# Two layer norms' roots in one GpSimd call, a first norm moved to GpSimd, and a bias taken out of a matmul group

## The chip, the cores and the metric

The kernel runs on one core of a Trainium2 chip. The metric is the time on the device in microseconds (us), the median of the runs shown. A core has five engines with a program each: TensorE (PE in the profile; its weight loads are listed as PEld), VectorE (DVE), ScalarE (ACT), GpSimd (POOL) and SyncE (SP, which here issues most DMAs). They meet at semaphores. TensorE reads SBUF and writes PSUM.

## The reference, cut to what matters

There are 64 graphs of 128 nodes with 128 features each. `adj` holds 0 or 1 here, and `relu(a + b)` below stands for a residual step.

```python
def reference(x, adj, ...):
    h = relu(layernorm(x))
    # _direction, summed over three sets of relations; only rel1 = [1] occurs in this adj
    hW   = h @ W_loop.T
    g    = hW @ Wg_loop.T
    vals = (hW + b_loop) * sigmoid(g + bg_loop)
    x    = x + relu((adj.T == 1) @ vals)
    h = relu(layernorm(x))
    f = h @ W_w.T + W_b
    q = f @ Q_w.T + Q_b
    k = f @ K_w.T + K_b
    e = leaky(q @ k.T / sqrt(128), 0.2)
    a = softmax(where(adj == 0, -1e9, e))
    return x + relu(a @ f)
```

## The kernel before, in words

The 64 graphs are worked in 16 groups of four (`PER` = 4), so most tiles are 128 x 512: nodes on the partitions, four graphs side by side. Products of weights alone are folded once at the start. For each group the steps are:

1. Layer 1. DVE takes mean and variance (`first_statistics`: `bn_stats`, `bn_aggr` into `mv`), POOL the root `rstd` (`first_deviation`: add EPS, then `pow` with -0.5), DVE the norm (`first_norm`, line 699, four instructions of 128 x 128). PE turns the result (`turn_first`, line 953), ACT does the relu (`relu_first`). PE forms both the half of h and the gate's argument (`gates`): per graph 128 columns of h and 128 of the gate, side by side in the two PSUM banks of `b_hg`. Each pair of graphs first gets a product of `spread` and `parts` that lays both biases into 512 columns (line 995), and then one product of 256 columns per graph is added (line 996). ACT takes the tanh of the gate's columns into `th`, DVE forms `vals = (th + 1) * h` straight from PSUM (`gated_values`, line 718), PE multiplies by the 0/1 matrix (`relational`, line 1006), DVE adds x (`residual`).
2. Layer 2. DVE takes the statistics, POOL the root and the negated mean (`second_deviation`) and the norm (`second_norm`, line 346, four of 128 x 128). PE turns it, ACT does the relu, PE forms `hW` in the same banks `b_hg` (`hw_product`, line 1022), DVE brings it to SBUF (`hw_to_sbuf`, line 738); PE forms v and the scores (`v_product`, `scores`), DVE the logits, ACT the exponentials, PE turns them (`turn_p`) and multiplies (`weighted`, line 1042), ACT scales (`attention`, line 442), and POOL adds x1 (`add_attention`, line 353). SP stores.

The order of each engine's work is written out by hand, in `sync_program`, `pool_program`, `scalar_program`, `vector_program` and `tensor_program`: groups in different stages are interleaved. A step waits on counts in `S[name]`, both for its data and for the buffer it will overwrite; `gates` and `hw_product` share `b_hg`, so each waits until the other's result has been read (`vals=`, `hwS=`). Most tiles have two buffers; x has 6, adj 4 and y 8. `keep_busy` issues products without use. The profile calls the tiles that take turns in one place `pool_of_tiles`.

At the end the sum of squares of adj shows whether it held anything but 0 and 1: `flag_rows` (DVE, lines 795 to 799), a product by PE (`turn_flag`, line 1084) and `flag_all`. The second program that such an adj would start is not run with these inputs.

At the start SP and ACT both issue loads: ACT half of x of group 0, the gate's two bias rows and the three score weights `W_w`, `Q_w`, `K_w`; SP the rest. `turn_score_weights` on PE (lines 1057 to 1062) needs the score weights.

Of the kernel before, what the change touches and what calls it, by code (L numbers as in the profile page):

```python
# [23 lines left out]
Y_RING = 8  # L24
LAST = GROUPS - 1
# [10 lines left out]
    "xn0_first h0_turned_first h0T_first hg_first tanh_first vals_first"  # L36
# [32 lines left out]
def build(nc, t, out):  # L69
# [4 lines left out]
    with ExitStack() as ctx:  # L74
# [30 lines left out]
        steep = sb("steep", [128, W])  # L105
        logits = [sb(f"logits{r}", [128, W]) for r in two]
# [6 lines left out]
        mv = [[sb(f"mv{k}_{r}", [128, PER, 2]) for r in two] for k in two]  # L113
        var_eps = [[sb(f"var_eps{k}_{r}", [128, PER]) for r in two] for k in two]
        rstd = [[sb(f"rstd{k}_{r}", [128, PER]) for r in two] for k in two]
        neg_mean = [sb(f"neg_mean{r}", [128, PER]) for r in two]
# [8 lines left out]
        minus_half = sb("minus_half", [128, PER])  # L125
# [58 lines left out]
        b_agg = bank("b_agg")  # L184
        hg_view = b_hg[:, :].rearrange("p (b k) -> p b k", b=PER)
# [68 lines left out]
        def load_gate_rows(engine):  # L254

            engine.wait_ge(rows_zeroed, 1)
            engine.dma_start(rows[0:96:32, 0:D], t["L0_gnn_b_loop"].to_broadcast([3, D])).then_inc(rows_in, 16)  # L257
            engine.dma_start(rows[0:96:32, D:2 * D], t["L0_gnn_bg_loop"].to_broadcast([3, D])).then_inc(rows_in, 16)
# [10 lines left out]
        def sync_program(sp, S):  # L269
            load_first_half(sp, S, 1)  # L270
            load_gate_weights(sp)
            load_x(sp, S, 1)
            load_score_biases(sp)
# [7 lines left out]
            load_x(sp, S, 5)  # L281
            load_adj(sp, S, 4)
            load_adj(sp, S, 5)
            load_x(sp, S, 6)
            load_x(sp, S, 7)
            load_x(sp, S, 8)
            load_x(sp, S, 9)
            load_adj(sp, S, 6)
            load_adj(sp, S, 7)
            load_x(sp, S, 10)  # L290
            load_x(sp, S, 11)
            load_adj(sp, S, 8)
            store(sp, S, 0)
            store(sp, S, 1)
            load_adj(sp, S, 9)
            load_x(sp, S, 12)
            store(sp, S, 2)
            load_adj(sp, S, 10)
            load_x(sp, S, 13)
            load_x(sp, S, 14)  # L300
            load_adj(sp, S, 11)
            store(sp, S, 3)
            load_adj(sp, S, 12)
            store(sp, S, 4)
            load_x(sp, S, 15)
            load_adj(sp, S, 13)
            store(sp, S, 5)
            store(sp, S, 6)
            load_adj(sp, S, 14)
# [13 lines left out]

        def first_deviation(pool, S, g):
            r = g % 2
            pool.wait_ge(S["stats0"], g + 1)
            wait(pool, S["xn0"], g - 1)
            pool.tensor_scalar(var_eps[0][r][:, :], mv[0][r][:, :, 1], EPS, 1.0, ALU.add, ALU.mult).then_inc(S["var_eps0"], 1)
            pool.wait_ge(S["var_eps0"], g + 1)
            pool.tensor_tensor(rstd[0][r][:, :], var_eps[0][r][:, :], minus_half[:, :], ALU.pow).then_inc(S["rstd0"], 1)  # L330

        def second_deviation(pool, S, g):
            r = g % 2
            pool.wait_ge(S["stats1"], g + 1)
            wait(pool, S["xn1"], g - 1)
            pool.tensor_scalar(neg_mean[r][:, :], mv[1][r][:, :, 0], -1.0, 0.0, ALU.mult, ALU.add)  # L336
            pool.tensor_scalar(var_eps[1][r][:, :], mv[1][r][:, :, 1], EPS, 1.0, ALU.add, ALU.mult).then_inc(S["var_eps1"], 1)
            pool.wait_ge(S["var_eps1"], g + 1)
            pool.tensor_tensor(rstd[1][r][:, :], var_eps[1][r][:, :], minus_half[:, :], ALU.pow).then_inc(S["rstd1"], 1)  # L339

        def second_norm(pool, S, g):
            r = g % 2
            pool.wait_ge(S["rstd1"], g + 1)
            wait(pool, S["h1_turned"], g - 1)
            for b in range(PER):
                ins = pool.tensor_scalar(graph(xn1[r], b), graph(x1[g % Y_RING], b), neg_mean[r][:, b:b + 1],  # L346
                                         rstd[1][r][:, b:b + 1], ALU.add, ALU.mult)
            ins.then_inc(S["xn1"], 1)
# [6 lines left out]
        def pool_program(pool, S):  # L355
# [3 lines left out]
            first_deviation(pool, S, 3)  # L359
            second_deviation(pool, S, 0)  # L360
            second_norm(pool, S, 0)
            first_deviation(pool, S, 4)
            second_deviation(pool, S, 1)
            second_norm(pool, S, 1)
            first_deviation(pool, S, 5)
            second_deviation(pool, S, 2)
            second_norm(pool, S, 2)
            second_deviation(pool, S, 3)
            first_deviation(pool, S, 6)
            second_norm(pool, S, 3)  # L370
            first_deviation(pool, S, 7)
            second_deviation(pool, S, 4)
            second_norm(pool, S, 4)
            first_deviation(pool, S, 8)
            first_deviation(pool, S, 9)
            add_attention(pool, S, 0)
            add_attention(pool, S, 1)
            second_deviation(pool, S, 5)
            second_norm(pool, S, 5)
            first_deviation(pool, S, 10)  # L380
            second_deviation(pool, S, 6)
            add_attention(pool, S, 2)
            second_norm(pool, S, 6)
            second_deviation(pool, S, 7)
            first_deviation(pool, S, 11)
            second_norm(pool, S, 7)
            second_deviation(pool, S, 8)
            second_norm(pool, S, 8)
            add_attention(pool, S, 3)
            add_attention(pool, S, 4)  # L390
            first_deviation(pool, S, 12)
            first_deviation(pool, S, 13)
            second_deviation(pool, S, 9)
            add_attention(pool, S, 5)
            second_norm(pool, S, 9)
            add_attention(pool, S, 6)
            second_deviation(pool, S, 10)
            second_norm(pool, S, 10)
            first_deviation(pool, S, 14)
            second_deviation(pool, S, 11)  # L400
            first_deviation(pool, S, 15)
            second_norm(pool, S, 11)
            add_attention(pool, S, 7)
            add_attention(pool, S, 8)
            second_deviation(pool, S, 12)
            second_norm(pool, S, 12)
            add_attention(pool, S, 9)
            second_deviation(pool, S, 13)
            second_norm(pool, S, 13)
            second_deviation(pool, S, 14)  # L410
            second_norm(pool, S, 14)
            second_deviation(pool, S, 15)
            add_attention(pool, S, 10)
# [68 lines left out]
        def gate_tanh(act, S, g, half=None):  # L482
# [4 lines left out]
            nc.scalar.activation(by_graph(th[g % 2])[:, two, :], hg_view[:, two, D:2 * D], ACT.Tanh, scale=0.5)\  # L487
# [11 lines left out]
        def fold_queries_keys(act):  # L499
            act.wait_ge(score_products_done, 2)  # L500
            nc.scalar.activation(A[:, :], b_pv[:, 0:D], ACT.Copy)
# [14 lines left out]
        def scalar_program(act, S):  # L516
            fold_gate_weights(act)
            fold_gate_product(act)
            one_hot(act, S, 0)
            relu_first(act, S, 0, half=0)  # L520
            relu_first(act, S, 0, half=1)
            mask(act, S, 0)
            gate_tanh(act, S, 0, half=0)
            mask(act, S, 1)
# [3 lines left out]
            one_hot(act, S, 1)  # L528
            one_hot(act, S, 2)
            gate_tanh(act, S, 1)  # L530
            relu_first(act, S, 2)
            gate_tanh(act, S, 2)
            fold_scores(act)
            relu_second(act, S, 0)
            relu_first(act, S, 3)
            v_to_sbuf(act, S, 0)
            one_hot(act, S, 3)
            gate_tanh(act, S, 3)
            one_hot(act, S, 4)
            relu_second(act, S, 1)  # L540
            relu_first(act, S, 4)
# [1080 lines left out]
```

## Time and profile before

| what | us |
|---|---|
| median of 3 runs (155.57, 156.00, 156.58) | 156.0 |
| the profiled execution | 154.03 |
| its span on the core | 152.2 |
| outside the span | 1.83 |

The page of the profile gives busy times by engine, the chain that ended last and the costliest groups of instructions. The trace behind it can be asked for the chain in order of time, for a timeline, and for the busy time of each engine in a stretch, with the clock that TensorE was granted there as a share of 2.4 GHz. The mean granted clock was 0.979.

### The profile page before, as it was taken

The page shows a single profiled execution, that of the slowest core. Times are in us where ns is not written, and L with a number is a line of the kernel's source. Part 1 is how long each engine was busy: PE and PEld are TensorE (multiplying, and loading weights), DVE is VectorE, ACT ScalarE, POOL GpSimd, SP SyncE. Part 2 cuts the span into 40 slices and gives each one's busy share as a digit, 9 for nine tenths or more (in the row PEclk, how much of TensorE's full clock was granted, in tenths as well). Part 3 has the DMA queues.
Part 4 walks back from the last instruction along what each step waited for, and adds up shares of the span by engine and source line. Part 5 has one row for each costly group of instructions (what it writes and reads, how often), then busy time and mean ns, then how long its engine had stood idle before and what let it go on. Part 6 is the DMA issues. An engine that isn't in the chain of part 4 may idle for free.

```text
span 152.2 us, 3498 instructions
## 1 busy us (share of the span) xinstructions
PE 142.3 (93%) x955; PEld 121.0 (80%) x955; DVE 120.5 (79%) x552; ACT 105.8 (70%) x291; POOL 90.8 (60%) x173
## 2 busy tenths in 40 slices
PE   6699999999999999999999999999999999979950
PEld 2377887888889888979799878888979797968830
DVE  0797999799998989998997999589756666698622
ACT  0646623676887866894969793978894967678871
POOL 8333385974808498934799395919756438183330
PEclk9978999999999999999999999999999999999996
DMA  3996402211221426051406522022220100022225
GB/s 112 269 297 168 125 20 69 69 37 36 73 81 59 126 82 187 22 167 42 125 19 179 163 61 86 0 69 69 69 78 26 46 0 4 0 68 70 69 73 144
DMA packets 26136, 13.16 MB, mean 86 GB/s; under 512 B 890, under 2 KB 26115, under 8 KB 26115
## 3 DMA queue, kind: packets, MB, share of 16 engines
q1 hardware_dynamic: 25398, 12.59, 29.2%
q10 hardware_dynamic: 716, 0.33, 0.8%
q8 instruction: 8, 0.13, 0.4%
q14 instruction: 14, 0.11, 0.2%
HBM read 8.72 MB, written 4.19 MB: 85 GB/s over the span
## 4 chain that ended last, share of the span: by engine, by line
PE 82%; DVE 6%; ACT 3%; issue 3%; ACTq 2%; DMA 2%; DVEq 0%
PE b_hg L996 19%; PE b_agg L1006 9%; PE b_e L1033 9%; PE b_hg L1022 8%; PE b_turn L953 8%; PE b_pv L1042 8%; PE b_v L1015 8%; PE b_hg L995 5%; PE b_v L953 4%; PE b_e L1031 2%; DMA K_w<-in_L_gnn_K_w 2%; ACT att L442 2%; DVE pool_of_tiles L699 2%; DVE steep L749 1%; ACTq L257 1%
## 5 line engine op out<-in xcount | busy, mean ns | idle before, releaser
L996 PE MATMUL b_hg<-w_hg,pool_of_tiles 128*128 128x256 f32 x128 | 33.8, 387 | 0.0
L680 DVE BATCH_NORM_STATS2 bn<-pool_of_tiles 128x6 f32<-128x128 f32 x128 | 27.4, 277 | 3.7 <-DMA pool_of_tiles<-in_x 3.5
L996 PEld LDWEIGHTS b_hg<-w_hg,pool_of_tiles 128*128 128x128 f32 x128 | 25.1, 196 | 5.3 <-issue 0.6
L346 POOL TENSOR_SCALAR pool_of_tiles<-pool_of_tiles,neg_mean,rstd 128x128 f32<-128x128 f32 x60 | 26.8, 459 | 1.1
L353 POOL TENSOR_TENSOR pool_of_tiles<-att,pool_of_tiles 128x512 f32<-128x512 f32 x15 | 19.1, 1281 | 8.8 <-ACT att L442 8.7
L478 ACT ACTIVATE p<-logits,neg_max 128x128 f32<-128x128 f32 x64 | 20.4, 393 | 4.0 <-DVE neg_max L755 4.0
L336 POOL TENSOR_SCALAR neg_mean<-mv 128x4 f32<-128x4 f32 x16 | 3.1, 193 | 31.1 <-DVE mv L684 30.8
L442 ACT ACTIVATE att<-b_pv,rinv 128x128 f32<-128x128 f32 x64 | 18.1, 372 | 1.7 <-DVE rinv L762 1.7
L487 ACT ACTIVATE th<-b_hg 128x512 f32<-128x512 f32 (+1 forms) x17 | 9.8, 577 | 13.1 <-PE b_hg L996 13.1
L699 DVE TENSOR_SCALAR pool_of_tiles<-pool_of_tiles,mv,rstd 128x128 f32<-128x128 f32 x64 | 18.7, 358 | 0.0
L1042 PE MATMUL b_pv<-hW,pT 128*128 128x129 f32 x128 | 17.2, 277 | 1.3 <-ACT pT L471 0.9
L1042 PEld LDWEIGHTS b_pv<-hW,pT 128*128 128x128 f32 x128 | 15.7, 191 | 2.9 <-issue 1.4
L1022 PE MATMUL b_hg<-w_hw,pool_of_tiles 128*128 128x130 f32 x128 | 17.2, 276 | 0.3 <-issue 0.3
L339 POOL TENSOR_TENSOR rstd<-var_eps,minus_half 128x4 f32<-128x4 f32 x16 | 16.4, 1025 | 1.3
L738 DVE TENSOR_TENSOR hW<-b_hg,hw_row 128x520 f32<-128x520 f32 (+1 forms) x17 | 11.3, 662 | 7.5 <-PE b_hg L1022 7.3
L1006 PE MATMUL b_agg<-vals,onehot 128*128 128x128 f32 x128 | 17.0, 275 | 0.1
L1033 PEld LDWEIGHTS b_e<-pool_of_tiles,vT 128*128 128x128 f32 x124 | 16.3, 192 | 1.0
L330 POOL TENSOR_TENSOR rstd<-var_eps,minus_half 128x4 f32<-128x4 f32 x16 | 16.3, 1017 | 1.3
L1006 PEld LDWEIGHTS b_agg<-vals,onehot 128*128 128x128 f32 x128 | 15.8, 192 | 1.4 <-issue 1.3
L1022 PEld LDWEIGHTS b_hg<-w_hw,pool_of_tiles 128*128 128x128 f32 x128 | 15.9, 191 | 1.1 <-issue 1.0
L1033 PE MATMUL b_e<-pool_of_tiles,vT 128*128 128x128 f32 x124 | 16.4, 275 | 0.0
L755 DVE CUSTOM_DVE_ANT_0 logits<-b_e,steep 128x128 f32<-128x128 f32 x62 | 14.4, 288 | 2.1
(124 smaller groups left out, 260.0 us busy)
## 6 DMA issues: line engine op xcount, KB each, us to landing
adj<-in_adj SPq DMA_DIRECT2D x16, 256.0 KB, 3.0
pool_of_tiles<-in_x SPq DMA_DIRECT2D x15, 256.0 KB, 3.0
out<-pool_of_tiles SPq DMA_DIRECT2D x15, 256.0 KB, 2.4
out<-pool_of_tiles SPq DMA_DIRECT2D x2, 128.0 KB, 2.3
pool_of_tiles<-in_x ACTq DMA_DIRECT2D x1, 128.0 KB, 2.7
pool_of_tiles<-in_x SPq DMA_DIRECT2D x1, 128.0 KB, 2.5
W_loop<-in_L_gnn_W_loop SPq DMA_DIRECT2D x1, 64.0 KB, 2.4
Wg_loop<-in_L_gnn_Wg_loop SPq DMA_DIRECT2D x1, 64.0 KB, 2.4
```

The source lines that it names most:

```text
L346: ins = pool.tensor_scalar(graph(xn1[r], b), graph(x1[g % Y_RING], b), neg_mean[r][:, b:b + 1], rstd[1][r][:, b:b + 1], ALU.add, ALU.mult)
L353: pool.tensor_tensor(x1[r][:, :], att[g % 2][:, :], x1[r][:, :], ALU.add).then_inc(S["y"], 1)
L442: ins = nc.scalar.activation(graph(att[r], b), pv_view[:, b, 0:D], ACT.Relu, scale=rinv[r][:, b:b + 1])
L478: ins = nc.scalar.activation(graph(p[r], b), graph(logits[r], b), ACT.Exp, bias=neg_max[r][:, b:b + 1], scale=-1.0)
L680: ins = nc.vector.bn_stats(bn[k][r][:, b, :], graph(tile, b))
L699: ins = nc.vector.tensor_scalar(graph(xn0[r], b), graph(x[g % X_RING], b), mv[0][r][:, b, 0:1], rstd[0][r][:, b:b + 1], ALU.subtract, ALU. ...
L953: ins = nc.tensor.transpose(graph(bank_, b), graph(tile, b), ident[:, :])
L996: ins = nc.tensor.matmul(hg_view[:, b, :], graph(h0T[g % 2], b), w_hg[:, :], start=False, stop=b % 2 == 1)
L1006: ins = nc.tensor.matmul(graph(b_agg, b), graph(onehot[g % 2], b), graph(vals[g % 2], b), start=True, stop=True)
L1022: ins = nc.tensor.matmul(hg_view[:, b, 0:HW_COLS], graph(h1T[g % 2], b), w_hw[:, :], start=True, stop=True)
L1033: ins = nc.tensor.matmul(graph(e, b), graph(vT[g % 2], b), graph(h1T[g % 2], b), start=False, stop=b == graphs_of(half)[-1])
L1042: ins = nc.tensor.matmul(pv_view[:, b, 0:D + 1], graph(pT[g % 2], b), hW[g % 2][:, b, 0:D + 1], start=True, stop=True)
```

## The change

- **Roots.** A new `both_deviations(g)` on POOL makes one add, one negation and one `pow` of 128 x 8 for the second norm of group g and the first norm of group g + 3, for g = 0 to 12. The old calls of 128 x 4 remain for the first norms of groups 0 to 2 and the second norms of groups 13 to 15.
- **First norm.** From group 3 on it runs on POOL (`first_norm_here`), with the negated mean added; groups 0 to 2 stay on DVE.
- **Biases.** From group 1 on (`gates_apart`), h lies in one bank and the gate in the other. h is four products of 128 columns without a bias, signalled by itself; the gate has one bias product of 512 columns and four products of 128. DVE adds h's bias from `gate_row` on the way to SBUF (`bias_h`), and `gated_values` reads `h_biased`. `gate_row` comes from one more product and one more ACT copy at the start. `hw_product` waits for `h_biased` and the tanh where it waited for `vals`.
- **Loads at the start.** The gate's own bias row and the score weights are issued by SP, the score biases by ACT. SP's later loads and stores are in another order.
- **Orders.** All five orders are written anew.

```diff
+AHEAD = 3
...
+        def both_deviations(pool, S, g):
+            r = g % 2
+            pool.wait_ge(S["stats1"], g + 1)
+            pool.wait_ge(S["stats0"], g + AHEAD + 1)
+            wait(pool, S["xn1"], g - 1)
+            wait(pool, S["xn0"], g + AHEAD - 1)
+            pool.tensor_scalar(variances[r][:, :, :], moments[r][:, :, :, 1], EPS, 1.0, ALU.add, ALU.mult)\
+                .then_inc(S["var_both"], 1)
+            pool.tensor_scalar(neg_means[r][:, :, :], moments[r][:, :, :, 0], -1.0, 0.0, ALU.mult, ALU.add)
+            pool.wait_ge(S["var_both"], g + 1)
+            pool.tensor_tensor(roots[r][:, :, :], variances[r][:, :, :],
+                               minus_half[:, :].rearrange("p (k b) -> p k b", k=2), ALU.pow).then_inc(S["rstd_both"], 1)
...
+        def first_norm_here(pool, S, g):
+            r = g % 2
+            m = (g + AHEAD) % 2
+            wait_for_first_root(pool, S, g)
+            wait(pool, S["h0_turned"], g - 1)
+            if g == AHEAD:
+                pool.wait_ge(S["xn0"], AHEAD)
+            for b in range(PER):
+                ins = pool.tensor_scalar(graph(xn0[r], b), graph(x[g % X_RING], b), neg_means[m][:, 0, b:b + 1],
+                                         rstd[0][m][:, b:b + 1], ALU.add, ALU.mult)
+            ins.then_inc(S["xn0"], 1)
...
-            nc.vector.scalar_tensor_tensor(by_graph(vals[g % 2])[:, two, :], by_graph(th[g % 2])[:, two, :], 1.0,
-                                           hg_view[:, two, 0:D], ALU.add, ALU.mult)\
+            wait(dve, S["h_biased"], g)
+            h = hg_view[:, two, 0:D] if g == 0 else by_graph(h_biased[g % 2])
+            nc.vector.scalar_tensor_tensor(by_graph(vals[g % 2])[:, two, :], by_graph(th[g % 2])[:, two, :], 1.0, h, ALU.add,
+                                           ALU.mult)\
                 .then_inc(S["vals_first" if first else "vals"], 1)
+
+        def bias_h(dve, S, g):
+            dve.wait_ge(S["h"], g)
+            dve.wait_ge(scores_folded, 1)
+            wait(dve, S["vals"], g - 1)
+            nc.vector.tensor_tensor(by_graph(h_biased[g % 2]), h_view[:, :, :],
+                                    gate_row[:, :].unsqueeze(1).to_broadcast([128, PER, D]), ALU.add)\
+                .then_inc(S["h_biased"], 1)
...
+        def gates_apart(pe, S, g, vals=0, hwS=0, h_biased=0, tanh=0):
+
+            pe.wait_ge(S["h0T"], g + 1)
...
+            for b in range(PER):
+                ins = nc.tensor.matmul(h_view[:, b, :], graph(h0T[g % 2], b), w_hg[:, 0:D], start=True, stop=True)
+            ins.then_inc(S["h"], 1)
+            nc.tensor.matmul(g_view[:, :, :], spread[:, :], parts[:, D:2 * D].unsqueeze(1).to_broadcast([128, PER, D]),
+                             start=True, stop=False)
+            for b in range(PER):
+                ins = nc.tensor.matmul(g_view[:, b, :], graph(h0T[g % 2], b), w_hg[:, D:2 * D], start=False, stop=b == PER - 1)
+            ins.then_inc(S["hg"], 1)
...
             gate_product(pe)
+            keep_busy(3)
+            turn_first(pe, S, 0, half=0)
             turn_score_weights(pe)
-            keep_busy(2)
-            turn_first(pe, S, 0, half=0)
             turn_first(pe, S, 0, half=1)
-            keep_busy(1)
```

POOL near the start, before: the last calls of `first_deviation(3)`, then the second root and norm of group 0, then the first root of group 4.

```order
L328 TENSOR_SCALAR var_eps_1<-mv_1 128x4
L330 TENSOR_TENSOR rstd_1<-var_eps_1,minus_half 128x4
L336 TENSOR_SCALAR neg_mean<-mv_0 128x4
L337 TENSOR_SCALAR var_eps_0<-mv_0 128x4
L339 TENSOR_TENSOR rstd_0<-var_eps_0,minus_half 128x4
L346 TENSOR_SCALAR pool_of_tiles<-pool_of_tiles,neg_mean,rstd_0 128x128 x4
L328 TENSOR_SCALAR var_eps_0<-mv_0 128x4
L330 TENSOR_TENSOR rstd_0<-var_eps_0,minus_half 128x4
```

The same place after: L395 is the second norm of group 0, L386 the first norm of group 3.

```order
L361 TENSOR_SCALAR variances<-moments 128x8
L363 TENSOR_SCALAR neg_means<-moments 128x8
L365 TENSOR_TENSOR roots<-variances,minus_half 128x8
L395 TENSOR_SCALAR pool_of_tiles<-pool_of_tiles,neg_means,roots 128x128 x4
L386 TENSOR_SCALAR pool_of_tiles<-pool_of_tiles,neg_means,roots 128x128 x4
```

The root of group 3's first norm no longer stands ahead of group 0's second statistics but with them, and its norm stands behind group 0's second norm.

PE around the gates of group 2, before: `gates(2)`, `relational(1)`, `turn_second(0)` (into `b_turn`), `turn_first(3)` (into `b_v`), `hw_product(0)`, `relational(2)`.

```order
L995 MATMUL b_hg<-parts,spread 128x512
L996 MATMUL b_hg<-w_hg,pool_of_tiles 128x256 x2
L995 MATMUL b_hg<-parts,spread 128x512
L996 MATMUL b_hg<-w_hg,pool_of_tiles 128x256 x2
L1006 MATMUL b_agg<-vals,onehot 128x128 x4
L953 MATMUL b_turn<-ident,pool_of_tiles 128x128 x4
L953 MATMUL b_v<-ident,pool_of_tiles 128x128 x4
L1022 MATMUL b_hg<-w_hw,pool_of_tiles 128x130 x4
L1006 MATMUL b_agg<-vals,onehot 128x128 x4
```

The same place after, where L1072 to L1077 are `gates_apart(2)`.

```order
L1072 MATMUL b_hg<-w_hg,pool_of_tiles 128x128 x4
L1074 MATMUL b_hg<-parts,spread 128x512
L1077 MATMUL b_hg<-w_hg,pool_of_tiles 128x128 x4
L1087 MATMUL b_agg<-vals,onehot 128x128 x4
L1018 MATMUL b_turn<-ident,pool_of_tiles 128x128 x4
L1087 MATMUL b_agg<-vals,onehot 128x128 x4
L1018 MATMUL b_v<-ident,pool_of_tiles 128x128 x4
L1105 MATMUL b_hg<-w_hw,pool_of_tiles 128x130 x4
```

One bias product is gone, and `relational(2)` stands ahead of `turn_first(3)`.

PE near the end, before: `weighted(12)`, `hw_product(14)`, `turn_flag`, `turn_p(13)`, `scores(14)`.

```order
L1042 MATMUL b_pv<-hW,pT 128x129 x4
L1022 MATMUL b_hg<-w_hw,pool_of_tiles 128x130 x4
L1084 MATMUL b_agg<-ident,over_row 1x128
L953 MATMUL b_turn<-ident,p 128x128 x4
L1031 MATMUL b_e<-masked,masker 128x512
```

The same place after.

```order
L1125 MATMUL b_pv<-hW,pT 128x129 x4
L1096 MATMUL b_v<-pool_of_tiles,w_v 128x512
L1105 MATMUL b_hg<-w_hw,pool_of_tiles 128x130 x4
L1018 MATMUL b_turn<-ident,p 128x128 x4
L1169 MATMUL b_agg<-ident,over_row 1x128
L1114 MATMUL b_e<-masked,masker 128x512
```

`turn_p(13)` has passed the product of the flag, and `v_product(14)` stands between the two.

## Rows read from the trace of the kernel before

**Rows 1.** The page's busy times: us, share of the span, instructions.

```profile
PE 142.3 (93%) x955; PEld 121.0 (80%) x955; DVE 120.5 (79%) x552; ACT 105.8 (70%) x291; POOL 90.8 (60%) x173
```

**Rows 2.** The page's chain that ended last, share of the span by engine.

```profile
PE 82%; DVE 6%; ACT 3%; issue 3%; ACTq 2%; DMA 2%; DVEq 0%
```

**Rows 3.** Windows: stretch, length; PE, PEld, DVE, ACT, POOL busy; granted clock, DMA, GB/s.

```profile
9.40:12.40 3.00, 3.00 (x10) 1.96 (x9) 2.93 (x20) 1.47 (x4) 1.61 (x4) 0.50 1.18 303
26.00:132.00 106.00, 105.73 (x736) 92.37 (x736) 88.79 (x407) 81.05 (x217) 70.17 (x128) 1.00 0.25 71
```

**Rows 4.** The chain in order of time, middle: start us, us, what.

```profile
26.86 0.22 PE b_hg L995
...
66.76 0.86 PE b_hg L996 x4
...
71.58 0.89 PE b_agg L1006 x8
...
74.88 0.86 PE b_hg L996 x4
```

**Rows 5.** Groups of POOL: out<-in, shapes, count, busy us, mean ns, idle before.

```profile
L346 POOL TENSOR_SCALAR pool_of_tiles<-pool_of_tiles,neg_mean,rstd 128x128 f32<-128x128 f32 x60 | 26.8, 459 | 1.1
L353 POOL TENSOR_TENSOR pool_of_tiles<-att,pool_of_tiles 128x512 f32<-128x512 f32 x15 | 19.1, 1281 | 8.8 <-ACT att L442 8.7
L339 POOL TENSOR_TENSOR rstd<-var_eps,minus_half 128x4 f32<-128x4 f32 x16 | 16.4, 1025 | 1.3
```

**Rows 6.** Groups of DVE, and one of ACT, forms kept apart.

```profile
L699 DVE TENSOR_SCALAR pool_of_tiles<-pool_of_tiles,mv,rstd 128x128 f32<-128x128 f32 x64 | 18.7, 358 | 0.0
...
L738 DVE TENSOR_TENSOR hW<-b_hg,hw_row 128x520 f32<-128x520 f32 x15 | 10.4, 693 | 6.3 <-PE b_hg L1022 6.2
...
L718 DVE SCALAR_TENSOR_TENSOR vals<-th,b_hg 128x512 f32<-128x512 f32 x15 | 10.2, 678 | 3.7 <-ACT th L487 3.6
...
L487 ACT ACTIVATE th<-b_hg 128x512 f32<-128x512 f32 x15 | 9.0, 603 | 11.4 <-PE b_hg L996 11.4
```

**Rows 7.** Timeline from 18 us, POOL and DVE: start us, us, instruction, idle before.

```profile
18.89 0.19 POOL L336 TENSOR_SCALAR neg_mean<-mv 128x4 f32<-128x4 f32 x1 [1.74 <-DVE mv L684]
...
19.29 1.11 DVE L699 TENSOR_SCALAR pool_of_tiles<-pool_of_tiles,mv,rstd 128x128 f32<-128x128 f32 x4
19.42 1.07 POOL L339 TENSOR_TENSOR rstd<-var_eps,minus_half 128x4 f32<-128x4 f32 x1
...
20.60 1.75 POOL L346 TENSOR_SCALAR pool_of_tiles<-pool_of_tiles,neg_mean,rstd 128x128 f32<-128x128 f32 x4
```

**Rows 8.** Timelines at 88 us and, of POOL and DVE, near the end.

```profile
88.14 1.41 POOL L353 TENSOR_TENSOR pool_of_tiles<-att,pool_of_tiles 128x512 f32<-128x512 f32 x1
...
88.43 1.97 DVE L699 TENSOR_SCALAR pool_of_tiles<-pool_of_tiles,mv,rstd 128x128 f32<-128x128 f32 x4
...
133.78 2.51 POOL L353 TENSOR_TENSOR pool_of_tiles<-att,pool_of_tiles 128x512 f32<-128x512 f32 x2
...
135.15 1.17 DVE L797 TENSOR_SCALAR over<-counted 128x16 f32<-128x16 f32 x1
```

**Rows 9.** The chain in order of time, start of the program.

```profile
4.24 3.09 DMA K_w<-in_L_gnn_K_w
...
9.86 0.43 PE b_hg L958
10.28 0.43 PE b_hg L995
10.71 1.71 PE b_hg L996 x4
...
23.24 0.44 PE b_v L953 x4
```

**Rows 10.** Timeline of PE near the end: start us, us, instruction, idle before.

```profile
136.58 0.27 PE L1084 MATMUL b_agg<-ident,over_row 128*1 128x128 f32 x1 [0.86 <-DVE over_row L799]
...
139.12 1.13 PE L1042 MATMUL b_pv<-hW,pT 128*128 128x129 f32 x8 [0.27 <-ACT att L442]
```

More of the change, by code:

```diff
@@ L105, in build @@
         steep = sb("steep", [128, W])
+        h_biased = [sb(f"h_biased{r}", [128, W]) for r in two]
+        gate_row = sb("gate_row", [128, D])
         logits = [sb(f"logits{r}", [128, W]) for r in two]
@@ L676, in statistics @@
             r = g % 2
+            m = (g + AHEAD) % 2 if k == 0 else r
             for b in range(PER):
@@ L1169, in tensor_program @@
             turn_second(pe, S, 7, pT=6)
             scores(pe, S, 6)
+            hw_product(pe, S, 7, h_biased=9, tanh=10)
             v_product(pe, S, 7, h0T=11)
+            weighted(pe, S, 5)
             relational(pe, S, 9)
-            hw_product(pe, S, 7, vals=10)
+            turn_p(pe, S, 6, h1T=8)
+            gates_apart(pe, S, 10, hwS=8)
+            turn_second(pe, S, 8, pT=7)
             scores(pe, S, 7)
-            turn_p(pe, S, 6, h1T=8)
-            gates(pe, S, 10, hwS=8)
@@ L1202, in tensor_program @@
             scores(pe, S, 10)
             turn_first(pe, S, 14, vT=11)
-            turn_second(pe, S, 11, pT=10)
-            gates(pe, S, 13, hwS=11)
+            weighted(pe, S, 9)
+            relational(pe, S, 13)
+            hw_product(pe, S, 11, h_biased=13, tanh=14)
             v_product(pe, S, 11, h0T=15)
             turn_p(pe, S, 10, h1T=12)
-            weighted(pe, S, 9)
-            hw_product(pe, S, 11, vals=14)
+            gates_apart(pe, S, 14, hwS=12)
+            turn_second(pe, S, 12, pT=11)
@@ L1210, in tensor_program @@
             scores(pe, S, 11)
-            relational(pe, S, 13)
             turn_first(pe, S, 15, vT=12)
-            turn_second(pe, S, 12, pT=11)
-            gates(pe, S, 14, hwS=12)
+            hw_product(pe, S, 12, h_biased=14, tanh=15)
+            relational(pe, S, 14)
+            weighted(pe, S, 10)
+            turn_p(pe, S, 11, h1T=13)
             v_product(pe, S, 12, h0T=16)
-            turn_p(pe, S, 11, h1T=13)
-            weighted(pe, S, 10)
-            hw_product(pe, S, 12, vals=15)
@@ L1219, in tensor_program @@
-            relational(pe, S, 14)
+            gates_apart(pe, S, 15, hwS=13)
+            turn_second(pe, S, 13, pT=12)
             scores(pe, S, 12)
-            turn_second(pe, S, 13, pT=12)
-            gates(pe, S, 15, hwS=13)
             v_product(pe, S, 13, vT=13)
+            relational(pe, S, 15)
             weighted(pe, S, 11)
-            relational(pe, S, 15)
+            hw_product(pe, S, 13, h_biased=15, tanh=16)
             turn_p(pe, S, 12, h1T=14)
-            hw_product(pe, S, 13, vals=16)
+            scores(pe, S, 13)
```

509 lines of the change are left out of this document (269 added, 240 removed).

## The prediction

> **What bounds the kernel now.** I read the chain that ended last first: 82% of it is PE [rows 2]. Then the windows: from 26 to 132 us PE is busy 105.73 of 106 us at a granted clock of 1.00, the 2.4 GHz level, while DVE works 88.79 and POOL 70.17 us there [rows 3]. So in the middle only less work for PE, or a new wait of PE, moves the time. In the chain in order of time, the gates of one group follow those of the group before after 8.12 us (66.76 to 74.88) [rows 4]. DVE is busy 120.5 us of the span and POOL 90.8 [rows 1]: both have room on average, and their work counts only where PE waits for it, at the start and the end. The sum is made against the profiled execution, 154.03 us, which is 1.97 below the median of 156.0; I add the difference to the median.
>
> **PE's products.** A group's gates now take two bias products of 0.22 and two pairs of 256-column products of 0.86: 2.16 us [rows 4]. After, eight products of 128 columns, whose price is that of line 1006, 0.89 for four graphs: 2 x 0.89 + 0.22 = 2.00 us. That is 0.16 less in each of groups 1 to 15, all of it on the path: **-2.4**. Line 1006 takes another weight tile per graph too, so its row has the reloads in it. The one product and one copy more for `gate_row` are about 0.1 at the start, inside the next term's bounds.
>
> **GpSimd's work.** What goes: 13 roots of about 1.03 and their adds of 0.19, 15.9 us [rows 5, 7]. What comes: 13 first norms of 4 x 0.459 = 1.84, 23.9 us [rows 5]. How long a `pow` of eight columns takes, no row shows. The low end is the price of a call, 1.03: an add of 512 columns takes 1.28 and one of 4 columns 0.19, so columns add little there [rows 5, 7]. The high end is by columns: 1.03 less 0.19 is 0.84 for four columns, so 1.86. I take the low end, since the only POOL rows that differ in columns grow so slowly, and keep the other as a rival. A group then needs 0.53 (18.89 to 19.42) + 1.18 (19.42 to 20.60) + 2 x 1.84 + 1.28 = 6.67 us, or 7.51 by columns, against PE's new period of 8.12 - 0.16 = 7.96 [rows 4, 5, 7]. It fits either way, and POOL ends near 99 us busy, or near 110.
>
> **VectorE's work.** 13 of 16 first norms go, 18.7 x 13 / 16 = 15.2 us; 15 `bias_h` come, priced by the 520-column add from PSUM at 0.69: 10.3 us [rows 6]. DVE falls to about 115 us. I cost this at nothing: PE covers it (rows 3 show DVE with 17 us free in 106). If the cover were gone, one late `bias_h` would cost its 0.69 once, since PE needs `h_biased` before `hw_product`.
>
> **Collisions of the two.** Undisturbed, DVE's four norm instructions took 1.11 us [rows 7]; under an add of POOL at 88.14, which took 1.41 where the mean is 1.28, the same four took 1.97 [rows 5, 8]. The one-column flag step at 135.15 took 1.17 and ended with POOL's two adds, at 136.32 against 136.29 [rows 8]. So the two engines hold each other up, by an instruction's length. The change takes most DVE norms away, but `vals` now reads two tiles from SBUF, where one of its inputs was in PSUM.
> The Trainium skill (SBUF — State Buffer, Who interferes with whom) says that a DVE instruction with two SBUF inputs contends with a GpSimd instruction that reads SBUF and that the later one is blocked for the whole instruction, which speaks against this change; the rows at 88 and 135 us agree with a block, but none shows it for `vals`. By that rule each `vals` could wait up to one add, 1.28 us.
> Where would it bite? After the gates of group 12 PE has `turn_first`, `scores` and `turn_second` to do, 0.44 + (0.22 + 0.89) + 0.44 = 1.99 us, before `relational(12)`; the tanh (0.60), `vals` (0.68) and three hand-offs of 0.11 (as from 20.49 to 20.60 on POOL) take 1.61 [rows 4, 6, 7, 9]. The other groups have 2.4 us or more by the same rows. So 0.38 us of cover stand at the tightest place, and I take **+0.2** in all, from 0 up to the 2.4 of the second rival.
>
> **The start.** PE's gates of group 0 begin at 10.28, right behind a product without use of 0.43 from 9.86, which no longer stands there [rows 9]. The weights that gate the chain move from ACT's queue (issue of `K_w` at 4.24, landing 3.09 later) to the eighth place of SP's queue, which I estimate at half a microsecond later, but PE now turns the first half ahead of them [rows 9]. I take **-0.4**, from 0 (the later weights eat it) to -0.7. The stretch from 9.4 to 12.4 runs at a granted clock of 0.50, the 1.2 GHz level, and the first four gates products take 1.71 where they take 0.86 later [rows 3, 4, 9]; if the clock rises one such step sooner or later, that is 0.86 either way.
>
> **PE waits for GpSimd at the start.** Group 3's first norm was made by DVE at 19.29 [rows 7], long before PE turned it at 23.24 [rows 9]. Now it stands behind the root from 18.89 (to 20.60) and group 0's second norm: 20.60 + 2 x 1.84 = 24.28, with 0.1 for the hand-off 24.4. PE would come to it at 23.24 - 0.32 (two shorter gates) + 0.89 (`relational(2)` is now ahead) = 23.8. That is a wait of 0.6. For group 4 the same count has POOL done at about 30.2 and PE there at 30.1: 0.1. **+0.7**; both shift with the start. By columns 0.84 more for group 3 and 0.2 for group 4.
>
> **The end.** PE stood before the flag's product until 136.58, waiting for the step that POOL's adds held, and only then turned p of group 13, whose `weighted` began at 139.12 [rows 8, 10]. Now `turn_p(13)` goes first, and of the 0.86 that PE was idle ahead of the flag's product most is filled; the last norm's first half goes ahead of the flag on DVE. What is late next is ACT's scaling of group 12 and the last group's scores. I take **-0.7**, from 0 (the scaling is as late as before) to -1.0.
>
> The sum: -2.4 + 0.2 - 0.4 + 0.7 - 0.7 = -2.6. The profiled execution goes to 151.4, the median to **153.4 us**. SP's new order and the earlier places of loads cost nothing as long as x stands six groups deep; a load that came late would show as a wait of DVE's statistics.
>
> **Rivals.**
> 1. *The eight-column root is priced by columns* (1.86), PE stays the bound. For it: 0.84 of the 1.03 is over what a plain instruction of this size takes [rows 5, 7]. Against: nothing but the slow growth of the add. 153.4 + 0.84 + 0.2 = 154.4.
> 2. *`vals` is held by POOL* so that PE waits at `relational` in every group and the 0.16 goes. For it: the rows at 88 and 135 us. Against: PE has 1.99 us or more there, so the hold must exceed 0.38, and most POOL instructions are norms of 0.46 [rows 5]. -0.4 + 0.7 - 0.7 = -0.4, with the 2.4 and the 0.2 gone: 155.6.
> 3. *Slower: GpSimd becomes the bound.* Its need by columns is 7.51; the add grown to 1.41 (+0.13) and a hold of one `vals` of 0.68 per group make 8.32 [rows 6, 8]. It decides from 7.96 on: PE then waits for norms, 0.36 in each of 13 groups, 4.7, and the later root's 1.04 at the start: 153.4 + 5.7 = 159.1. Against it: it needs both the high price and a hold in every group, and POOL has 30% free in the middle [rows 3].
> 4. *The gates are no shorter:* twice as many products could lose 10 ns each, 16 x 10 = 0.16 per group. Then 153.4 + 2.4 = 155.8. Against it: line 1006's row.
>
> **How the numbers follow.** The forecast has 0.50, rival 1 0.22, rival 2 0.13, rival 3 0.10, rival 4 0.05. A change of 1% (1.56 us) is about what a measurement of this kernel can tell from none: faster means below 154.44. The forecast's own range is 153.4 with the start to -0.7, the tail to -1.0, the collisions and PE's wait to 0 (151.6 at the very best, so some 152.0), and up to 154.5 with the tail at 0 and the start at -0.1. Faster: 0.47 of the forecast and 0.11 of rival 1, 0.58. Same: 0.03 + 0.11 + rival 2's 0.12 + 0.04 of rival 4, 0.30. Slower: rival 3 and 0.02 from the edges of 2 and 4, 0.12. The range 152.0 to 156.6 takes in all but rival 3, and some 0.08 at both edges.
>
> **What would show it.** In the changed kernel's page: the root of 128 x 8 at 1.03 or 1.86; line 1072 and line 1077 at 0.89 each and one bias product a group; gates 7.96 apart; POOL near 99 or 110, DVE near 115; a wait of about 0.6 before `turn_first(3)`; `vals` at 0.68 away from POOL's adds and longer under them; the flag's product no longer in the chain. I am wrong if PE shows waits in the middle named after POOL's norms or DVE's `vals`, or if the gates' products take over 0.95 for eight.

## The result, and the profile after

The changed kernel takes **150.83 us** (median of 5, 150.53 to 152.41), the kernel before 156.0 in the same comparison (5 executions, 154.31 to 157.07). The ratio is 0.974, with a 95% interval of 0.969 to 0.979. Measured again later, it was 150.69 against 155.92, ratio 0.968 (0.964 to 0.972). I had forecast 153.4, between 152.0 and 156.6: the direction was right, the gain of 2.6 us only half of the 5.2 that came, and the time lies below my range. The ratios leave out executions more than 1.5% above the fastest of their kernel, which in some comparisons below are most of those of the kernel before, so the text there compares medians of all executions.

The profiled executions differ by much less than the medians: 154.03 us before and 152.41 after, 1.62. The first is short for its kernel, the second the longest of five. That was the first sign of where the prediction failed: what varies from execution to execution is itself a cost, and in the changed kernel most executions do not pay it.

Page of the changed kernel: busy times [rows 1] and the chain by engine [rows 2].

```profile
PE 141.2 (94%) x1062; PEld 125.1 (83%) x1062; DVE 115.4 (77%) x515; ACT 107.4 (71%) x292; POOL 108.4 (72%) x199
...
PE 84%; DVE 3%; ACT 3%; POOL 2%; DMA 2%; issue 2%; SPq 1%; ACTq 0%; DVEq 0%
```

DVE has 5 us less and POOL 18 more than before, and PE is the bound still. The windows of the changed kernel, with the columns of [rows 3], and the gates of two groups in its chain, as [rows 4]:

```profile
26.00:132.00 106.00, 105.78 (x844) 97.35 (x843) 86.82 (x383) 83.73 (x221) 89.96 (x159) 1.00 0.27 76
```

```profile
82.79 0.89 PE b_hg L1072 x8
83.68 0.21 PE b_hg L1074
83.90 0.89 PE b_hg L1077 x8
...
90.75 0.89 PE b_hg L1072 x8
```

A group's gates take 0.89 + 0.21 + 0.89 = 1.99 us and follow each other after 7.96, as forecast (2.00 and 7.96). Groups of POOL, then of DVE [rows 5, 6]:

```profile
L395 POOL TENSOR_SCALAR pool_of_tiles<-pool_of_tiles,neg_means,roots 128x128 f32<-128x128 f32 x60 | 27.6, 473 | 0.5
...
L386 POOL TENSOR_SCALAR pool_of_tiles<-pool_of_tiles,neg_means,roots 128x128 f32<-128x128 f32 x52 | 24.5, 484 | 0.5
L365 POOL TENSOR_TENSOR roots<-variances,minus_half 128x8 f32<-128x8 f32 x13 | 21.4, 1643 | 0.0
```

```profile
L773 DVE SCALAR_TENSOR_TENSOR vals<-th,h_biased 128x512 f32<-128x512 f32 x15 | 10.6, 703 | 3.9 <-ACT th L537 3.6
...
L781 DVE TENSOR_TENSOR h_biased<-b_hg,gate_row 128x512 f32<-128x512 f32 x15 | 10.0, 669 | 1.1 <-PE b_hg L1072 1.1
```

The root of eight columns takes 1.64 us, nearer to my price by columns (1.86) than to the price of a call (1.03) that I chose. `vals` grew from 0.678 to 0.703 us, 15 x 0.025 = 0.4 in all. What PE waits for in the changed kernel (us in total, times, longest):

```profile
PE b_pv L1125 <- ACT pT L520: 0.9, 1, 0.9
PE b_agg L1087 <- DVE pool_of_tiles L789: 0.7, 1, 0.7
...
PE b_v L1018 <- POOL pool_of_tiles L386: 0.2, 1, 0.2
```

The first is the last group's end, as before. The second is `relational(2)`, ready to start at 23.21 and held to 23.88 by the residual of group 1; the third is `turn_first(4)` at 31.31, which waits for POOL's norm. The wait for the flag's step [rows 10] is gone.

### The profile page after: what moved, and what is told of

It is laid out like the page before. It is cut to its first block, busy times and chain, and to the rows that moved or that the text cites. A ratio compares the mean times of both kernels' runs of the same rounds, so it can differ in the third digit from the quotient of the medians.

```text
span 150.6 us, 3720 instructions
## 1 busy us (share of the span) xinstructions
PE 141.2 (94%) x1062; PEld 125.1 (83%) x1062; DVE 115.4 (77%) x515; ACT 107.4 (71%) x292; POOL 108.4 (72%) x199
## 4 chain that ended last, share of the span: by engine, by line
PE 84%; DVE 3%; ACT 3%; POOL 2%; DMA 2%; issue 2%; SPq 1%; ACTq 0%; DVEq 0%
PE b_hg L1105 10%; PE b_pv L1125 9%; PE b_hg L1072 9%; PE b_e L1116 9%; PE b_agg L1087 8%; PE b_v L1096 8%; PE b_hg L1077 8%; PE b_turn L1018 8%; PE b_v L1018 5%; PE b_e L1114 2%; PE b_hg L1074 2%; DMA Wg_loop<-in_L_gnn_Wg_loop 2%; POOL pool_of_tiles L386 1%; PE b_hg L1061 1%; PE b_hg L1023 1%
## 5 line engine op out<-in xcount | busy, mean ns | idle before, releaser
L395 POOL TENSOR_SCALAR pool_of_tiles<-pool_of_tiles,neg_means,roots 128x128 f32<-128x128 f32 x60 | 27.6, 473 | 0.5
L386 POOL TENSOR_SCALAR pool_of_tiles<-pool_of_tiles,neg_means,roots 128x128 f32<-128x128 f32 x52 | 24.5, 484 | 0.5
L365 POOL TENSOR_TENSOR roots<-variances,minus_half 128x8 f32<-128x8 f32 x13 | 21.4, 1643 | 0.0
L1072 PEld LDWEIGHTS b_hg<-w_hg,pool_of_tiles 128*128 128x128 f32 x120 | 14.7, 192 | 2.2 <-issue 1.7
L1072 PE MATMUL b_hg<-w_hg,pool_of_tiles 128*128 128x128 f32 x120 | 16.1, 277 | 0.2 <-ACT pool_of_tiles L476 0.2
L1077 PEld LDWEIGHTS b_hg<-w_hg,pool_of_tiles 128*128 128x128 f32 x120 | 15.8, 192 | 0.6
L1096 PE MATMUL b_v<-pool_of_tiles,w_v 128*128 128x512 f32 (+1 forms) x32 | 16.1, 584 | 0.0
```

What stands on the lines that cost most here:

```text
L365: pool.tensor_tensor(roots[r][:, :, :], variances[r][:, :, :], minus_half[:, :].rearrange("p (k b) -> p k b", k=2), ALU.pow).then_inc(S["r ...
L386: ins = pool.tensor_scalar(graph(xn0[r], b), graph(x[g % X_RING], b), neg_means[m][:, 0, b:b + 1], rstd[0][m][:, b:b + 1], ALU.add, ALU.mult)
L1072: ins = nc.tensor.matmul(h_view[:, b, :], graph(h0T[g % 2], b), w_hg[:, 0:D], start=True, stop=True)
L1077: ins = nc.tensor.matmul(g_view[:, b, :], graph(h0T[g % 2], b), w_hg[:, D:2 * D], start=False, stop=b == PER - 1)
L1096: nc.tensor.matmul(out_bank[:, c], w_v[:, :], h1T[g % 2][:, c], start=True, stop=True).then_inc(S["v"], 1)
```

## Experiments

### The start

Four runs shared a chip with 23 executions of before (median 155.41): before once more, before with the new start alone, the changed kernel with the old start, and before with the gates apart (below). The changed kernel itself was measured again on another chip (150.69); distances from it are taken from that median.

> The kernel before, unchanged, for a second profile. Start theory (most of what the prediction missed was lost by the old start in most executions, which the profiled execution at 154.03 happened not to lose): the median stays near 156.0, and in a profile near the median the gates of group 0 begin at 11.5 to 12.5 us instead of 10.28, the middle being the same (gates 8.12 apart). Order theory (the missing part lies in the middle and the end): the gates of group 0 begin at 10.3 again and the time between them or after group 15 is longer by some 2 us.

Measured: 155.95 (12 executions, 154.61 to 156.57); the profiled one took 156.13. The start of its chain, as [rows 9]:

```profile
4.24 4.04 DMA K_w<-in_L_gnn_K_w
...
8.32 0.48 PE b_pv L1057
...
10.59 0.97 PE b_hg L958 x2
...
12.84 0.43 PE b_hg L995
13.26 1.47 PE b_hg L996 x4
```

`K_w` lands 0.95 later than in the profile on which I predicted, and the gates of group 0 begin at 12.84, 2.56 later. Only 0.95 of that is the wait itself. The windows of this run, with the columns of [rows 3], tell the rest:

```profile
6.00:8.00 2.00, 0.49 (x2) 0.30 (x2) 1.85 (x6) 0.82 (x5) 0.38 (x1) 0.88 1.05 309
8.00:10.00 2.00, 1.68 (x7) 1.35 (x8) 1.97 (x12) 0.72 (x2) 0.00 (x0) 0.50 1.15 304
10.00:12.00 2.00, 2.00 (x9) 1.51 (x10) 1.47 (x10) 0.00 (x0) 1.20 (x2) 0.50 1.11 287
12.00:14.00 2.00, 2.00 (x7) 1.35 (x7) 1.55 (x9) 1.47 (x4) 1.20 (x2) 0.50 0.49 124
```

PE works 0.49 of the 2 us from 6 to 8 while it waits for the score weights; then the granted clock is 0.50, the 1.2 GHz level, until after 14 us, and the products there cost twice as much (0.97 for the two of line 958 that cost 0.54 in the first profile, where the granted clock was still 1.00):

```profile
8.68 0.54 PE b_hg L958 x2
```

In that first profile PE stood only 0.4 us for `K_w` (it landed at 7.33), and the low stretch came later, the one in [rows 3].

> The kernel before with the changed start alone: the gate's row and the score weights on SP, the score biases on ACT, PE's, ACT's and DVE's start order as in the changed kernel. Start theory: 2 to 3 us below before, 153 to 154. Order theory: as I predicted this part, 0 to 0.7 below before, 155.3 to 156.

```diff
             load_first_half(sp, S, 1)
+            load_gate_row(sp, 1)
             load_gate_weights(sp)
             load_x(sp, S, 1)
-            load_score_biases(sp)
+            load_score_weights(sp)
...
             gate_product(pe)
-            turn_score_weights(pe)
-            keep_busy(2)
+            keep_busy(3)
             turn_first(pe, S, 0, half=0)
+            turn_score_weights(pe)
             turn_first(pe, S, 0, half=1)
-            keep_busy(1)
```

Measured: 152.62 (152.19 to 153.53), 2.8 below before, ratio 0.984 (0.979 to 0.989). ACT's and DVE's orders at the start move with it. The start alone is worth more than half of the whole change, and the title does not name it.

> The changed kernel with the start of before (loads and start orders). Start theory: 2 to 3 us above the changed kernel, 153 to 154, and spread over 2 us as before is. Order theory: 0 to 0.7 above it, 150.8 to 151.5.

The edit is that of the run above, backwards, in the changed kernel. Measured: 154.57 (152.81 to 155.19), 3.9 above the changed kernel. Both fit the start theory. Whether it is the clock or the order, the next three tell.

> The kernel before with six more products without use between the gate's product and the score weights, where PE stood idle for K_w (0.44 us in the first profile, 1.39 in the second, 155.95 us): PE gets 1.28 us more of work and nothing else changes. Clock theory (what the old start loses is the 1.2 GHz level that follows PE's idling): no granted clock of 0.50 between 7 and 15 us, and the median falls by 1 to 2 us, to 154 to 155. If the old start loses by the place of the score weights in the orders and queues alone, it stays at 155.9 or gets longer by up to 1.3.

```diff
             gate_product(pe)
+            keep_busy(6)
             turn_score_weights(pe)
```

Measured: 154.24 (153.89 to 156.19) beside 155.76 for before: 1.28 us of products without use more (the filler below), and 1.5 us less time at the median. It makes no execution shorter than before's shortest (153.12, and the ratio is 1.005, 0.998 to 1.011); it makes the long ones rarer: 13 of before's 17 took over 155.2, 4 of 12 here. Its windows, where the second profile of before was at 0.50:

```profile
6.00:8.00 2.00, 1.55 (x8) 0.95 (x9) 1.87 (x6) 1.00 (x6) 0.26 (x1) 1.00 1.06 316
8.00:10.00 2.00, 2.00 (x16) 1.55 (x14) 1.97 (x13) 0.56 (x2) 0.07 (x1) 1.00 1.09 298
10.00:12.00 2.00, 1.87 (x11) 1.26 (x10) 1.97 (x13) 1.44 (x5) 1.33 (x3) 1.00 1.20 295
```

Its executions fall into two groups, eight from 153.9 to 154.7 and four from 155.7 to 156.2, at the same mean clocks; what parts them is open. The recorded mean clock does not order before's own executions either: in the comparisons here 30 of 80 at 0.987 to 0.990 took 155.1 to 156.2, longer than the 16 at 0.976 to 0.979 (153.9 to 154.8). So the low clock that the windows show is one loss of the old start, and it may not be the only one.

> The changed kernel without its three products without use between the gate's product and the turn of group 0: PE then stands idle for some 1.5 us there and has 0.64 us less to do; no other step moves. Clock theory: stretches at a granted clock of 0.50 come back after that idle time, and the median rises by 1 to 3 us, to 152 to 154. Order theory (the new start gains by its order): 150.7 or below.

```diff
             gate_product(pe)
-            keep_busy(3)
             turn_first(pe, S, 0, half=0)
```

Measured: 152.42 (151.72 to 155.1), 1.7 above the changed kernel with less for PE to do. Its windows:

```profile
6.00:8.00 2.00, 1.05 (x7) 0.83 (x7) 1.93 (x7) 0.35 (x3) 0.15 (x1) 1.00 0.86 248
8.00:10.00 2.00, 2.00 (x12) 1.71 (x11) 1.92 (x12) 1.46 (x5) 0.74 (x2) 0.74 1.01 287
10.00:12.00 2.00, 2.00 (x6) 1.37 (x6) 1.97 (x13) 1.02 (x3) 1.69 (x3) 0.50 1.09 309
```

PE works 1.05 of 2 us, and the 0.50 is back, around the gates of group 0.

> The changed kernel with the start of before (154.57) and six more products without use where PE waits for K_w. Clock theory: as much is won back as in the kernel before (1.5 us), 152.8 to 153.3, and the rest of the 3.9 between the two starts is their order (the score weights ahead of group 0). If the old start's loss is the order alone: 154.6 or more.

The edit is the `keep_busy(6)` of above, in the changed kernel with the old start. Measured: 152.22 (151.35 to 153.93), 2.35 below the same kernel without the filler. Here too two of the six took 153.9, at the same mean clock. So of the 3.9 between the two starts about 2.35 go with PE's idle time and the low clock behind it. The rest, 1.5, goes with the order: the first 256-column products of group 0's gates start at 10.86 in this run's timeline of PE, and at 9.60 in the changed kernel's second profile, both at full speed, 1.26 apart:

```profile
10.86 1.02 PE L1060 MATMUL b_hg<-w_hg,pool_of_tiles 128*128 128x256 f32 x4
```

The order is worth about as much in the kernel before (154.24 with the filler, 152.62 with the new start, 1.62 apart, on two chips). So the start is worth more in the changed kernel by the part that the filler wins back, 2.35 against 1.5; why that part differs is open.

> The changed kernel, unchanged, beside the others and for a second profile. Start theory, after the first four runs: the old start lets PE stand idle for the score weights, and the products around the first gates then run at the 1.2 GHz level; with the new start this is rare. So the median is 150.8, its runs lie within 0.5 us but for a few, and a profile near the median has the gates of group 0 begin near 9.5 us at full speed, where the first profile had 11.0 after products at half speed. Rival (the new start gains by its order alone, whatever the clock): the gates of group 0 begin at 11.0 again.

Measured: 150.69 (150.56 to 150.76). PE's timeline at the start of that second profile:

```profile
6.08 0.81 PE L1023 MATMUL b_hg<-spread 128*128 128x512 bf16 x3
...
9.38 0.38 PE L1060 MATMUL b_hg<-parts,spread 128*128 128x512 bf16 x1
9.60 1.03 PE L1061 MATMUL b_hg<-w_hg,pool_of_tiles 128*128 128x256 f32 x4
```

In the first profile of the changed kernel the same three products took 1.49, half the speed, and the gates products started at 11.02, 1.42 later. That execution was 1.73 us longer than this one.

### The parts

The separate gates in the kernel before, then the changed kernel with one part undone each.

> The kernel before with h and the gate apart, one bias product for the gate and h's bias added by DVE; DVE keeps all first norms. If PE alone counts, 15 x 0.16 = 2.4 below before, 153.6, with gates 7.96 apart. If DVE, which then has about 131 us of work, holds PE up, some of it is gone: 154.5 to 157, with waits of PE named after DVE.

```diff
-            gates(pe, S, 3, hwS=1)
+            gates_apart(pe, S, 3, hwS=1)
...
+            bias_h(dve, S, 3)
             gated_values(dve, S, 3)
```

Measured: 160.08 (158.78 to 160.9), 4.7 **above** before. PE has 2.4 us less to do and waits, most of all for `vals`; from 26 to 132 us it works 101.58 of the 106, where it works 105.73 before:

```profile
26.00:132.00 106.00, 101.58 (x788) 92.60 (x800) 96.09 (x412) 78.08 (x207) 69.86 (x124) 1.00 0.25 73
```

```profile
PE b_hg L1068 <- DVE vals L725: 2.0, 3, 0.8
PE b_agg L1052 <- issue: 1.4, 4, 0.7
```

> The changed kernel with the first norms of groups 3 to 15 back on DVE, the common roots kept. If moving the norm is what makes room for bias_h (the kernel before with the gates apart alone took 160.1, 4.7 above before), DVE is again the bound: 5 to 7 above the changed kernel, 156 to 158, with PE's waits named after DVE. If the common root and the orders alone made the room, it stays within 1 of it, below 152.

```diff
-            first_norm_here(pool, S, 4)
...
+            first_norm(dve, S, 4)
             second_statistics(dve, S, 2)
```

Measured: 156.87 (155.05 to 157.06), 6.2 above the changed kernel. DVE is busy 83.43 of the 95 us from 35 to 130, and PE works 91.54 of them, not 95.00 (first row this run, second the changed kernel's first profile):

```profile
35.00:130.00 95.00, 91.54 (x715) 83.89 (x714) 83.43 (x367) 70.54 (x184) 56.33 (x90) 0.98 0.26 73
...
35.00:130.00 95.00, 95.00 (x766) 88.16 (x765) 77.43 (x343) 75.38 (x200) 79.75 (x140) 1.00 0.27 76
```

PE's longest wait is for a norm on DVE; in the stretch from 35 to 70, in which it lies, the mean granted clock is 0.95:

```profile
PE b_v L1018 <- DVE pool_of_tiles L739: 2.4, 2, 2.2
```

Both figures, 4.7 and 6.2, hold for one order of DVE each; no other place for the norms or for `bias_h` was tried.

> The changed kernel with h and the gate joined again, both biases by two products a group, no bias_h. By my term for PE's products: 15 x 0.16 = 2.4 above the changed kernel, 153.2, gates' products 2.16 a group. If the separate gates gained nothing beyond what the orders did: 150.8 to 151.3.

```diff
-            gates_apart(pe, S, 3, hwS=1)
+            gates(pe, S, 3, hwS=1)
...
-            bias_h(dve, S, 3)
             gated_values(dve, S, 3)
```

Measured: 154.08, 3.4 above the changed kernel. Four of its six executions, 154.00 to 154.37, have a mean clock of 0.977 to 0.980; the two at 0.992 and 0.997 took 152.91 and 152.98, which is 2.2 to 2.3 above. That is near the products' 2.4, but other things are in it: in the profile the gates are 8.12 apart again, PE waits 1.0 for `vals` ahead of group 2's gates, where the changed kernel does not wait, and the last store's issue is 0.8 shorter than in the changed kernel's second profile. The other four have a lower mean clock; none of them was profiled.

> The changed kernel with the common root of 128 x 8 (1.64 us in its trace) made as two of 128 x 4 (1.02 each): 0.4 us more of POOL per group for 13 groups, 5.2 in all. If POOL has room in the middle (it works 79 of 95 us there) only the groups at the start are later, by 0.4 to 0.8: 151.1 to 151.5. If POOL is next to be the bound: above 153.

```diff
-            pool.tensor_tensor(roots[r][:, :, :], variances[r][:, :, :],
-                               minus_half[:, :].rearrange("p (k b) -> p k b", k=2), ALU.pow).then_inc(S["rstd_both"], 1)
+            pool.tensor_tensor(roots[r][:, 1, :], variances[r][:, 1, :], minus_half[:, 0:PER], ALU.pow)
+            pool.tensor_tensor(roots[r][:, 0, :], variances[r][:, 0, :], minus_half[:, 0:PER], ALU.pow)\
+                .then_inc(S["rstd_both"], 1)
```

Measured: 151.5 (150.9 to 151.82), 0.8 above the changed kernel for 5 us more on POOL. POOL has room; what is left is the start of the pipeline, where PE waits 0.8 for a second norm in this run's profile.

> The changed kernel with group 3 as before: its root by itself ahead of group 0's second root, its first norm on DVE. If PE's waits and late steps around 22 to 32 us come from POOL's queue (root 1.64, norm 1.75, norm 2.2), as my term of +0.7 says, it is 0.4 to 0.9 below the changed kernel, 149.9 to 150.4. If they come from the gated values and the residual of groups 1 and 2 on DVE, it stays the same or gets longer by the 1.1 of that norm on DVE.

```diff
-            both_deviations(pool, S, 0)
+            first_deviation(pool, S, 3)
+            second_deviation(pool, S, 0)
             second_norm(pool, S, 0)
-            first_norm_here(pool, S, 3)
...
             gated_values(dve, S, 1)
+            first_norm(dve, S, 3)
```

Measured: 151.05 (150.65 to 151.44), 0.35 above. A shorter POOL queue there gains nothing: `relational` still waits 0.7 for DVE's residual, and a new wait of 0.4 stands at `turn_second`.

> The changed kernel with the flag's steps where they stood before: the product of the flag ahead of turn_p(13), the flag's rows ahead of the last norm on DVE, the last root ahead of POOL's add 10. By my term for the end it is 0.7 (0 to 1.0) above the changed kernel, 151.4; if the waits that are left there end at the same time anyway, 150.7.

```diff
-            turn_p(pe, S, 13, h1T=15)
             turn_flag(pe, S)
+            turn_p(pe, S, 13, h1T=15)
```

Measured: 151.3 (150.5 to 151.56), 0.6 above. PE's waits have 0.4 for the flag's rows and 0.3 for ACT's scaling back. The executions overlap with the changed kernel's, but the profiles agree: from the scores at 128.23 to the last `weighted` at 143.19 this run needs 14.96 us, and the changed kernel's second profile 14.28 for the same steps (128.56 to 142.84), 0.68 less. A wait of 0.8 for a second norm, early at 21.8, is not the flag's.

> A try at a faster version: the changed kernel with DVE's first norm of group 0's first half ahead of the last two steps of folding the bias rows (0.31 and 0.42). In its second profile PE stood 0.76 us before turning that half, waiting for the norm at 7.00, whose root was ready at 6.37. If that wait is the start of the chain, 0.4 to 0.7 below the changed kernel, 150.0 to 150.3; if the weights or the rows are late next, 150.7.

```diff
             first_norm(dve, S, 0, half=0)
+            fold_gate_rows_end(dve)
             first_norm(dve, S, 0, half=1)
```

Measured: 150.46 (149.96 to 151.06), 0.2 below the changed kernel: inconclusive. PE's wait of 0.76 is gone, in part because the three products without use ahead of it took 1.17 here and 0.81 there. But in this run's timeline the score weights are turned at 8.03, 0.05 behind the landing of `K_w`, and the gates begin at 9.54, no earlier than the 9.38 above: the weights are late next.

## Why the prediction was right and wrong

- **The step that failed is the start.** I put it at -0.4, from 0 to -0.7, with the clock as 0.86 either way. It is worth 2.8 us in the kernel before and 3.9 in the changed one, and filler put in and taken out moves the time by 1.5 to 2.35 of it. I had seen the stretch at 0.50 and priced it as a chance, not as a loss that the old start brings about: PE stands for `K_w`, and the clock falls behind that. And I read it in a short execution. The sum then went wrong a second time: I added the 1.97 between the profiled execution and the median as a constant, when a loss that varies is what the change mostly takes away. Without that constant the forecast is 151.4, 0.6 from the 150.83 measured, so most of the miss stands there.
- **PE's products**: right, 1.99 us a group and 7.96 apart; undoing them costs 2.2 to 2.3, with the other changes named there.
- **VectorE at nothing**: right for the whole change, wrong in its reason. I wrote that a late `bias_h` would cost its 0.69 once if the cover were gone. Without the norm's move it costs 4.7, and with the norm put back 6.2. The 17 free us in 106 were no cover; as I read the waits for `vals` and for norms, that is because DVE's steps stand in one order ahead of PE's. The norm's move is what lets the shorter gates count.
- **GpSimd**: the price of the root was wrong (1.64), as in rival 1, but not its time. PE works 95.00 of the 95 us from 35 to 130, so rival 3 is out too. POOL's 108.4 us are near the 110 of the other end.
- **Collisions**: the +0.2 was about right in size, but both engines pay. Of the 15 `vals`, 13 took 0.66 to 0.70 and two took 0.87: those two began 0.11 and 0.12 behind an instruction of POOL's norm. And the norm's instruction that comes due while `vals` runs takes about 0.9, where the others take 0.45:

```profile
47.54 0.45 POOL L395 TENSOR_SCALAR pool_of_tiles<-pool_of_tiles,neg_means,roots 128x128 f32<-128x128 f32 x1
...
47.66 0.87 DVE L773 SCALAR_TENSOR_TENSOR vals<-th,h_biased 128x512 f32<-128x512 f32 x1 [0.70 <-ACT th L537]
...
47.97 0.88 POOL L395 TENSOR_SCALAR pool_of_tiles<-pool_of_tiles,neg_means,roots 128x128 f32<-128x128 f32 x1
...
63.25 2.20 POOL L395 TENSOR_SCALAR pool_of_tiles<-pool_of_tiles,neg_means,roots 128x128 f32<-128x128 f32 x4
...
63.57 0.69 DVE L773 SCALAR_TENSOR_TENSOR vals<-th,h_biased 128x512 f32<-128x512 f32 x1 [0.35 <-ACT th L537]
```

  So a norm with `vals` in it takes 2.20 where four instructions take 1.74 or 1.75 undisturbed. The rule of the Trainium skill (SBUF — State Buffer, Who interferes with whom) that the later of the two is held agrees with these rows. Rival 2 needs `vals` held by more than 0.38 in every group, and the most that shows is 0.2, in two: PE works 95.00 of the 95 us from 35 to 130. What reaches PE is the 0.22 ahead of `turn_first(4)`, behind a norm that took 2.19.
- **PE's waits at 20 to 32 us**: +0.7 forecast, 0.67 + 0.22 measured (the 0.22 is the one of the collision), but the larger stands at `relational(2)` for DVE, not at `turn_first(3)` for POOL. I had costed `relational(2)` ahead of it without its own waits.
- **The end**: -0.7 forecast, 0.6 to 0.7 by the flag's old order.
- **Not foreseen**: the last two stores. From the end of DVE's last add to the end of the span before has 152.2 - 149.22 = 2.98 us, the changed kernel 150.6 - 146.77 = 3.83, and 3.5 in its second profile. SP's row of these two issues has 0.90 before and grows:

```profile
146.28 1.23 SPq L252 DMA_DIRECT2D out<-pool_of_tiles  x2
```

  It shows in most runs of the changed kernel (1.74 in the second profile, 1.27 with group 3 on DVE) and in before with the filler (2.11), but neither with the gates joined (0.91) nor with the norms on DVE (0.90). Its cause is open, and was not tried.

With the start at its 3.9 the parts add up: -3.9 - 2.2 - 0.6 + 0.9 for PE's waits + 0.5 to 0.9 for the last stores is -4.9 to -5.3, against the 5.2 measured.

Three things stay without a cause: why the filler wins back more in the changed kernel than in before, what parts the two groups of executions with the filler, and what is lost in before's executions at a mean clock of 0.987 to 0.990. The last section has a row that bears on the other two: products at half speed that the recorded clock does not show. None of these executions was profiled, so that it is the same there is not shown.

## What to carry to other kernels

Profile the kernel more than once before a prediction, and ask of a gap between the profiled execution and the median which stretch varies; a change to that stretch can take the gap with it. A short idle time of TensorE near the start can cost more than its length through the clock (2.56 us behind a wait that was 0.95 longer), and useless products in it can pay for themselves. Of an engine that works 84% of a stretch, free time is no cover for new work as long as its order puts that work ahead of what the bound engine waits for.

## What the runs showed of the hardware that I had not expected

- `pow` on GpSimd takes 1.02 us for four columns and 1.64 for eight: neither a price of a call nor one by columns.
- A granted clock of 1.00 in a row of the start does not show that TensorE runs at its full speed. In the first profile of the changed kernel the rows from 6 to 10 us say 1.00, while three products of 512 columns took 1.28 us in the chain, 0.43 each, twice the 0.22 of a later one. In the profile of before with the gates apart the rows up to 14 us say 1.00 and the mean of the execution is 0.996, yet the first four gates products, at 12.59, took 1.46, where the next four took 0.86:

```profile
8.00:10.00 2.00, 2.00 (x10) 1.47 (x8) 1.92 (x13) 1.09 (x4) 0.60 (x2) 1.00 0.95 282
```

```profile
7.17 1.28 PE b_hg L1023 x3
...
12.05 0.22 PE b_hg L1060
```

```profile
12.00:14.00 2.00, 2.00 (x7) 1.52 (x6) 0.90 (x4) 0.85 (x3) 1.19 (x2) 1.00 0.51 126
```

```profile
12.59 1.46 PE b_hg L1026 x4
...
14.26 0.86 PE b_hg L1026 x4
```

- VectorE and GpSimd, working on tiles in SBUF at the same time, can both lose: `vals` took 0.87 instead of 0.66 behind a norm's instruction on POOL, and the POOL instruction behind `vals` took 0.88 instead of 0.45. POOL's `pow` of eight columns, running at the same time, did not lengthen `vals`: 0.66 at 78.13, under a `pow` from 76.98 to 78.63.
